# Macaron block (FFN, attention, FFN) on one core: second batch's scores later, two transposes earlier, half of a weight mixing behind a gate

## What was changed

In the attention stage the first two scores of batch 1 stand behind three output tiles of batch 0 in place of two, and the last two scores behind all four. The transposes ("t", 2, 0, 0) and ("t", 2, 0, 1), of the second FFN's input, stand in front of the second local product of batch 1, `loc[1][1:]`. The order within each family that shares banks changes too: scores and outputs take other accumulator banks. In the first FFN VectorE does `last_mixing` 2 and 3 behind the gate of ("up", 0, 1, 0), not before it, and `split_w2s` 2 and 3 move back by one step on ScalarE and VectorE.

```diff
@@ attention()
         return ([("qk", 0, 0, 0)] + down[:2] + score[0][:2] + down[2:3] + score[0][2:] + down[3:]
                 + loc[0] + t[1] + val[0] + pt[0][:3] + [("qk", 0, 1, 0)] + loc[1][:1] + pt[0][3:] + vw[0]
-                + out[:2] + score[1][:2] + out[2:3] + score[1][2:] + out[3:] + val[1] + pt[1] + loc[1][1:]
-                + t[0][:2] + vw[1][:1] + t[0][2:3] + vw[1][1:2] + t[0][3:] + vw[1][2:])
+                + out[:3] + score[1][:2] + out[3:] + score[1][2:] + val[1] + pt[1] + t[0][:2] + loc[1][1:]
+                + vw[1][:1] + t[0][2:3] + vw[1][1:2] + t[0][3:] + vw[1][2:])
@@
-W2S_SPLITS_AFTER = {("up", 0, 0, 7): (0, 1), ("up", 0, 1, 0): (2, 3)}
+W2S_SPLITS_AFTER = {("up", 0, 0, 7): (0, 1), ("up", 0, 1, 1): (2, 3)}
@@ VectorE
                     for m in (0, 1):
                         split_w2s(m)
+                if s == ("up", 0, 1, 0):
                     for m in (2, 3):
                         last_mixing(m)
-                if s == ("up", 0, 1, 0):
+                if s == ("up", 0, 1, 1):
                     for m in (2, 3):
                         split_w2s(m)
```

## The computation

```python
# x: (2, 512, 256)
def ffn(x):      # W1, W3: (1024, 256), W2: (256, 1024)
    hidden = silu(x @ W1.T) * (x @ W3.T)
    return fwht(hidden) @ W2.T
def attn(x):     # expand: (64 + 1024, 256), project: (256, 512)
    h = layernorm(x) * ln_gamma + ln_beta
    query, key_, linear, pre = split(h @ expand.T, [32, 32, 512, 512])
    g = linear * gelu(pre)
    local, value = g[..., :256], g[..., 256:]
    scores = query @ key_.T / sqrt(32) + causal_distance_bias
    out = concat([local, softmax(scores) @ value]) @ project.T
    return x + out
x = x + 0.5 * ffn(layernorm(x))
x = x + attn(layernorm(x))
x = x + 0.5 * ffn(layernorm(x))
```

## Where the time went without the edit

| | |
|---|---|
| median of 3 runs | 202.59 us (202.47 to 202.61) |
| profiled execution | 202.58 us, span 200.9 us |
| TensorE matmul (PE) | 194.3 us busy, 97% |
| VectorE (DVE) | 136.5 us, 68% |
| ScalarE (ACT) | 96.4 us, 48% |
| GpSimd (POOL) | 50.0 us, 25% |
| mean granted TensorE clock | 0.998 |
| chain that ended last | PE 77%, DVE 11%, POOL 6% |

### Profiler output for the unedited kernel

The page is one execution under the profiler, slowest core; times in us unless marked ns, Lnnn a source line. Parts: engine busy times, 40 slices in busy tenths (PEclk is TensorE's granted clock), DMA queues, the critical chain, the costliest instruction groups (busy, mean ns, idle before and its releaser), DMA issues.

```text
span 200.9 us, 2880 instructions
## 1 busy us (share of the span) xinstructions
PE 194.3 (97%) x989; PEld 160.8 (80%) x989; DVE 136.5 (68%) x321; ACT 96.4 (48%) x189; POOL 50.0 (25%) x57
## 2 busy tenths in 40 slices
PE   7899999999999999999999999999999999999993
PEld 2598888788888888888877887888888888888882
DVE  3749777977869967899689897583763532355531
ACT  2377554769417762668763757312553101443200
POOL 4269695000469910397000200001000000000000
PEclk9999999999999999999999999999999999999999
DMA  5990000090000020000200000000000011000011
GB/s 161 364 302 24 0 2 0 0 340 4 0 0 0 3 52 0 0 3 3 52 0 0 3 2 0 0 3 2 0 0 0 3 52 52 0 0 3 0 52 52
DMA packets 4798, 7.72 MB, mean 38 GB/s; under 512 B 816, under 2 KB 3248, under 8 KB 4528
## 3 DMA queue, kind: packets, MB, share of 16 engines
q1 hardware_dynamic: 4352, 7.15, 10.8%
q10 hardware_dynamic: 432, 0.39, 0.6%
HBM read 5.97 MB, written 1.05 MB: 35 GB/s over the span
## 4 chain that ended last, share of the span: by engine, by line
PE 77%; DVE 11%; POOL 6%; DMA 2%; ACT 2%; issue 1%; SPq 0%; DVEq 0%
PE ring L971 44%; PE acc L971 31%; POOL w_raw L484 2%; DMA raw<-w_in 2%; POOL w_raw L482 2%; PE acc L1004 2%; DVE residual L862 1%; DVE normed L727 1%; DVE w_raw L683 1%; DVE residual L860 1%; DVE hidden_T L796 1%; DVE gated L790 1%; DVE bn L742 1%; DVE raw L842 1%; DVE probs_T L902 1%
## 5 line engine op out<-in xcount | busy, mean ns | idle before, releaser
L971 PE MATMUL ring<-normed_T,w_split 128*128 128x512 f32 (+1 forms) x408 | 90.6, 379 | 0.9 <-DVE normed_T L820 0.6
L971 PEld LDWEIGHTS ring<-normed_T,w_split 128*128 128x128 f32 x408 | 72.6, 188 | 15.5 <-DVE normed_T L820 1.1
L554 ACT ACTIVATE gated<-ring 128x512 f32<-128x512 f32 x40 | 23.8, 598 | 52.7 <-PE ring L971 51.3
L971 PE MATMUL acc<-w_split,hidden_T 128*128 128x512 f32 x240 | 44.9, 340 | 0.0
L790 DVE TENSOR_TENSOR gated<-gated,ring 128x512 f32<-128x512 f32 x34 | 23.2, 686 | 27.7 <-PE ring L971 27.4
L971 PEld LDWEIGHTS acc<-w_split,hidden_T 128*128 128x128 f32 x240 | 37.1, 188 | 6.0 <-DVE w_split L896 0.4
L796 DVE TENSOR_TENSOR hidden_T<-gated,hidden_T 128x512 fp32r<-128x512 f32 x32 | 22.7, 709 | 2.2 <-ACT hidden_T L561 1.8
L561 ACT ACTIVATE hidden_T<-gated 128x512 fp32r<-128x512 f32 x32 | 20.1, 628 | 6.2 <-DVE gated L790 5.7
L971 PE MATMUL ring<-normed_T,expand_split 128*128 128x512 f32 x96 | 22.9, 393 | 0.0
L860 DVE TENSOR_TENSOR residual<-residual,acc 128x256 f32<-128x256 f32 x24 | 10.0, 415 | 17.2 <-PE acc L971 17.2
L971 PEld LDWEIGHTS ring<-normed_T,expand_split 128*128 128x128 f32 x96 | 17.7, 188 | 3.7
(11 more groups left out here) (86 smaller groups left out, 187.8 us busy)
## 6 DMA issues: line engine op xcount, KB each, us to landing
raw<-w_in SPq DMA_DIRECT2D x7, 256.0 KB, 4.9
w_raw<-expand_in SPq DMA_DIRECT2D x1, 1152.0 KB, 5.2
w_raw<-w_in SPq DMA_DIRECT2D x1, 1024.0 KB, 7.4
out<-residual SPq DMA_DIRECT2D x8, 128.0 KB, 1.7
residual<-x_in SPq DMA_DIRECT2D x6, 128.0 KB, 6.7
w_raw<-proj_in SPq DMA_DIRECT2D x1, 512.0 KB, 6.1
normed<-normed SPq DMA_DIRECT2D x4, 128.0 KB, 2.2
residual<-x_in ACTq DMA_DIRECT2D x2, 128.0 KB, 2.8
```

Of the source, the lines that this page charges most:

```text
L554: nc.scalar.activation(gated[:, n % GATE_BUFS], ring_bank(s), ACT.Silu if s[0] == "up" else ACT.Gelu).then_inc(act_ready, 1)
L971: return nc.tensor.matmul(out, stationary, moving, start=start, stop=stop)
```

## Timing with the edit

Slower: a run takes 1.2% more time than it did.

The changed kernel took 205.32 us (median of 6 runs, 203.73 to 205.58) against 202.55 us before (202.38 to 202.61): a ratio of 1.0118, 95% interval 1.0102 to 1.0135, so 2.8 us slower.

The account below looks back on a forecast made before the run. The prediction took TensorE, busy 97% of the span, to bound the kernel. It summed +3.4 lost at transposes, -0.8 scores, -0.65 transpose waits and -0.3 gate to +1.65 us, 204.3 us, range 203.0 to 205.3.

Parts of the forecast that it names:

- VectorE's late low parts hold the banks: Second FFN's first two transposes: each waits for VectorE to write a probability tile's low part, 2.8 and 0.6 us, about 3.4 lost.
- the gate activation of value tile 0: Attention, batch 1: with VectorE's output-tile work ahead of the last logits, it comes about 1.9 us later, near 114.5.
- The later scores save TensorE 0.8 us: Attention scores of batch 1: short bank waits between scores and outputs go, saving TensorE some 0.8 us.
- The waits between the later transposes: Second FFN's input transposes: the waits between them, about 0.65 us, go.
- The gate in front of the mixing: First FFN: the 0.28 us wait at 37.45 goes, as the gate passes ahead of 1.3 us of mixing.
- Sum +1.65 us: Whole kernel: +3.4 - 0.8 - 0.65 - 0.3 us, giving 204.3 us; chance of slower 0.86.
- The way to the other side: Value gate and probabilities keep their places, banks free in time, only removed waits count: 201.2 us; chance of faster 0.09.
- The rival that the later exponentials and the table load cost the time: Attention: later scores delay exponentials, table load and value gate; 203 us or more with the transposes put back; no chance given.

## Review

### Why the prediction held, and which of its steps did not

The change made the kernel 2.8 us slower, 205.32 against 202.55 us. The main cause is the pair of transposes moved in front of the second local product. They write the two accumulator banks that hold transposed probabilities 0 and 1, which VectorE reads last. VectorE had four normalisations, a gate and two low parts of gated tiles still to do before it was through, work that the local product used to cover. TensorE stood for 2.2 us and 0.5 us. Moving only these transposes in the kernel before cost 1.5 us (204.11 against 202.63); putting them back in the changed kernel left it 0.4 us faster than before (202.23 against 202.63). In most runs 1.6 us more were lost behind the pause, where TensorE's clock was at half.

1. *VectorE's late low parts hold the banks, and TensorE loses about 3.4 us in front of the transposes (2.8 and 0.6 us).* Right in mechanism, somewhat large. The idle time in the trace is 2.21 and 0.49 us, 2.70 us in all. By TensorE's starts the loss was 3.2 us: from the probability transposes to the local product it took 3.58 us longer, and 0.36 us of that is what the two transposes took in the kernel before (119.36 to 119.72). The start-to-start measure holds more, since what stands back to back starts before the modelled end of what is in front (the local product before at 116.51, the probability transposes' end at 116.75), and what stands behind a wait doesn't. The prediction put the gate activation of value tile 0 1.9 us later and rounded up to 114.5 us. Counted from the start of output tile 0's weighted sum, it came 1.7 us later, and so did the last logits (7.18 us before, 109.60 - 102.42; 8.87 us after, 110.58 - 101.71), close to the 1.6 us of work put in front of them. Taking two of the four normalisations, 0.69 us together, out of VectorE's queue shortened the first wait by 0.66 us, so this queue is what sets it.

2. *The later scores save TensorE 0.8 us.* Right in the stretch: 0.76 us by the time the probability transposes begin. But it was no gain for the kernel. With the transposes at their old place, TensorE reached the second local product 1.77 us sooner and the second FFN only 0.71 us sooner, as it caught up with VectorE: two waits of 0.16 and 0.33 us were new there. In time, the gated mixing alone gave 0.5 us and mixing with later scores 0.4 us.

3. *The waits between the later transposes, about 0.65 us, go.* Right: that stretch is 1.00 us shorter, of which the two transposes that left it account for 0.36 us, so 0.64 us.

4. *The gate in front of the mixing saves 0.28 us, taken as 0.3.* Mis-sized: 0.6 us, as TensorE began the first Hadamard product 0.67 us sooner (39.66 against 40.33), of which 0.08 us comes from the start of the kernel. The profile's idle time before a matmul starts only where the modelled end of the one before it lies. The weight load in front of it had waited 0.70 us for the same gate, which was the better measure:

```profile
37.45 2.61 PEld L971 LDWEIGHTS ring<-normed_T,w_split 128*128 128x128 f32 x12 [0.70 <-DVE gated L790]
```

Alone, the gated mixing took the kernel from 202.53 to 202.03 us.

5. *Sum +1.65 us, 204.3 us, with the clock left out.* At full clock the sum by TensorE's starts is +3.2 - 0.76 - 0.64 - 0.71 = +1.1 us, which is what the spans show (202.0 and 200.9 us); the one run at full clock among the six took 203.73 us. The forecast was 0.5 us too high there, mostly by the gate. The step that failed is the one that was not taken: what the pause does to TensorE's clock, which the prediction put at nothing without saying so. In a traced run of the longer kind the granted clock fell from 1.00 to 0.50, its two levels of 2.4 and 1.2 GHz, from about 119 to 122.3 us, directly behind the two waits; between 115.6 and 118.9 us TensorE had done nothing but the two transposed tiles, 0.44 and 0.51 us. The local product's twelve matmuls took 4.58 us in place of 3.00 us. That is 1.6 us. It happened in 8 of 12 runs of the changed kernel, in five of the six that the median is taken from. With the pause filled by eight matmuls of zeros that change no output, the transposes began no sooner and none of five runs showed the fall; of six runs without them that were taken in the same rounds, three did. So TensorE's idleness in front of the transposes very likely brings the fall about; with so few runs the counts are the limit of what is shown. The Trainium skill says, on its page "TensorE: Matmul & The Clock Gate", in the section "What's actually happening", that the clock is let through at half or full rate by how busy the engine was recently. The traces agree: 0.50 and 1.00, with other values only in the microseconds in which it changed.

So 205.3 us is 202.55, plus 1.1 us of waiting net of what the rest gained, plus 1.6 us of half clock in most runs. The forecast of 204.3 us lay between the two kinds of runs, and the measured 205.32 us lies at the very end of its range of 203.0 to 205.3. The range had been drawn without a fall of the clock, so that it reached this far is in part luck.

The way to the other side was priced at 201.2 us, which doesn't follow from the prediction's own terms: all three savings come to 1.75 us, or 200.8 us, and without the one of the scores to 0.95 us, or 201.6 us. Nothing else rests on it.

The rival that the later exponentials and the table load cost the time is out: with them in place and the transposes put back the kernel is faster than before. They do make the first wait longer where the transposes are moved: 1.17 us without the later scores and the gated mixing, 2.21 us with them. The table load took 1.28 us in both kernels. The Trainium skill gives about 1283 ns for one, on its page "ScalarE: Activation LUTs", in "What ACT_TABLE_LOAD costs", and the traces agree for the load itself.

### What to carry to other kernels

Before moving a step on the busiest engine forward, find out who reads the bank that it will overwrite and how much that engine has in its queue ahead of the read: a product that stands between the two is not in the way, it is the cover. Gaining time ahead of such a place makes the wait longer, as the other engine's chain does not come along; take the same amount out of that chain (here two normalisations that nothing wanted yet), or the gain is given back. Here that shortened the wait by 0.66 us and left the kernel 0.75 us slower than before (203.28 against 202.53 us), so the better place for the transposes was behind the product. When a change lengthens a pause of TensorE, look at each run's granted clock and not only at one trace, as the traced execution can be of the rarer kind.

### What the runs showed of the hardware

The fall of the clock is not the same from run to run of one kernel. The waits given here are those of one or two traced executions of each kernel. With waits of 2.2 and 0.5 us (a transposed tile between) it fell in 8 of 12 runs, with 1.55 and 0.49 us in 1 of 5, with 1.17 and 0.50 us in none of 4, and with 0.49 and 0.50 us behind the filling matmuls in none of 5. The runs with the wait of 1.55 us were taken on another chip than those with the wait of 1.17 us, with the filling matmuls and at least six of the twelve, so it is not shown how the share of falls goes with the length of the pause. In the traced run it stayed at half for about 3.3 us and cost 1.6 us; with the shorter pause the one run that fell was 1.1 us longer than the others (204.37 against 203.28), of which there is no trace. Why it falls in one execution and not in the next, with the same waits to a hundredth of a microsecond (2.21 and 2.22 us in the two traces), these runs don't settle.
